# Scaling the one-hot instead of the gathered rows, and one wide comparison per batch, in the edge sums of a four-layer graph network

## The chip, the core and the metric

The kernel runs on one core of a Trainium2 chip. The metric is the device time of one execution in microseconds (us), as the median of three runs. A core has five engines with queues of their own: TensorE (PE; its weight loads are PEld), VectorE (DVE), ScalarE (ACT), GpSimd (POOL), and SyncE (SP), which issues plain transfers.

## The reference

The network has 3125 nodes with 256 features and 50,000 edges, sorted by `dst`. Each of four layers adds a graph part, an attention part and a routed feed-forward part to `x`. What matters here is the sum over edges, which occurs six times:

```python
# layer 0, by src: the same neighbours with two weights per edge
segment_sum(edge_weight[:, None]    * h[dst], src, 3125)
segment_sum(edge_weight_n2[:, None] * h[dst], src, 3125)
# layer 1, by dst
segment_sum(h[src], dst, 3125)
# layer 3, twice (W1 and W2): nodes to edges of the hypergraph, and back
m = segment_sum(xt[src], dst, 3125) * Binv[:, None]
out = segment_sum(m[dst], src, 3125) * Dinv[:, None]
```

Layer 2 takes a maximum over edges and an edge softmax, with code of their own.

## The kernel before

The nodes are split into 25 groups of 125 (`TP`). At the start the edges are sorted into 416 tiles (`ET_MAIN`) of 128 slots, such that all edges of a tile end in one group. For each slot a record holds the number of the other node, the place of the own node within its group (0 to 124) and, by source, the two weights; `edge_group` holds the group of each tile.

`sum_edges` (L419) goes over the tiles in Q = 104 batches of K = 4. For a batch `q`:

- GpSimd (L456) issues four indirect gathers, each of 128 rows of 256 f32, into `rows`, which has NB buffers: 4 in the weighted pass, 8 in the others. It waits until the buffer is free: in the weighted pass for `rows_scaled`, in the others for `summed`.
- VectorE's `choose` (L508) makes `pick`: for each tile a one-hot of 128 slots by 125 nodes, which compares the column number with the slot's place. It has four buffers.
- In the weighted pass alone, ScalarE's `scale` (L471) makes `scaled`: for each tile and each of the two weights (`words`), the 256 columns of `rows` times the slot's weight, eight instructions a batch. `scaled` has two buffers. ScalarE makes it as soon as the rows have landed and the buffer is free.
- TensorE's `add_up` (L486) multiplies: pick (stationary, 125 columns) times rows, or times the 512 columns of `scaled`, into PSUM. An f32 product is two matmul instructions with a weight load each, so a batch has eight.
- VectorE's `collect` (L516) adds each tile's 125 rows of PSUM to the rows of its group in `sums`. A drain follows each addition, and the last one signals `added`. The group's number must be in a register; `GroupNumbers` (L63) reads eight numbers for two batches, so every second `collect` starts with these register reads.

The order on each engine is written out by `run_slots` (L41): VectorE does `choose(q)`, then `collect(q-1)`, so the additions come one batch behind the picks. TensorE and ScalarE take one batch per slot. The loop is unrolled NB times, and the first two groups of NB batches are written out with constant addresses; behind them the addresses come from registers.

The six passes are layer 0 (`l0_edges`, by src, the weighted one), layer 1 (by dst, with `NodeOrder` beside it, which sorts records on ScalarE, TensorE and VectorE), and four of layer 3: two plain ones that also count edges (width 257), and two with attention work beside them (`MixTotals` in the third pass by dst, `MixRows` in the fourth by src), whose steps come in every fourth slot. Each pass is a block; the next starts when all engines are done.

`max_edges` of layer 2 (L1973) has a loop of the same kind. There VectorE's picks are already made by one comparison of 128x500 (L2125), and ScalarE scales 128x128 tiles (L2038).

Of the kernel before, what the change touches and what calls it, by code (L numbers as in the profile page):

```python
# [11 lines left out]
ALU = mybir.AluOpType  # L12
ACT = mybir.ActivationFunctionType
# [3 lines left out]
D = 256  # L17
TP = 125
# [122 lines left out]
class EdgeGroups:  # L141
# [7 lines left out]
    K, B = 8, 2  # L149
# [269 lines left out]
def sum_edges(core, name, table, records, edge_group, sums, words=(None,), counted=False, beside=None):  # L419

    nc = core.nc
    K, NB, NP = 4, 4 if words != (None,) else 8, 2
    Q = ET_MAIN // K
    weighted = words != (None,)
    nw = len(words)
    W = D + 1 if counted else D * nw
    assert not (counted and weighted)
    with ExitStack() as c:  # L430
        def sb(n, shape, dt=F32):
            return c.enter_context(nc.sbuf_tensor(f"{name}_{n}", shape, dt))

        def sem(n):
            return c.enter_context(nc.semaphore(f"{name}_{n}"))

        index = sb("index", [128, ET_MAIN], I32)
        rows = sb("rows", [128, NB, K, W if counted else D])
        if weighted:
            scaled = sb("scaled", [128, NP, K, W])  # L440
        pick = sb("pick", [128, 4, K, TP])
        psum = c.enter_context(nc.psum_tensor(f"{name}_psum", [128, NP, K, D if W == D else 512], F32))
        indexed, picked, rows_scaled, summed, added = (sem(n) for n in ("indexed", "picked", "rows_scaled", "summed", "added"))
        gathered = [core.software_dma_semaphore(f"{name}_gathered{b}") for b in range(NB)]
        rows_used = rows_scaled if weighted else summed
        if beside is not None:
            beside.allocate(c)
        block = c.enter_context(nc.Block())

        if beside is not None:  # L450
            @block.sync
            def _(sp):
                beside.sync(sp)

        @block.gpsimd
        def _(pool):  # L456
            pool.wait_ge(indexed, 1)
            for q in range(Q):
                if q >= NB:
                    pool.wait_ge(rows_used, q - (NB - 1))  # L460
                for t in range(q * K, (q + 1) * K):
                    nc.gpsimd.indirect_dma_start(  # L462
                        out=rows[:, q % NB, t % K, 0:D], out_offset=None, in_=table,
                        in_offset=bass.IndirectOffsetOnAxis(ap=index[:, t:t + 1].bitcast(U32), axis=0),
                    ).then_inc(gathered[q % NB], 16)

        @block.scalar
        def _(act):
            nc.scalar.copy(index[:], records[:, 0:ET_MAIN, 0]).then_inc(indexed, 1)

            def scale(q, j):  # L471
                act.wait_ge(gathered[j], (q - j) * (16 * K // NB) + 16 * K)
                reuse(act, summed, q, j, NP, NB)
                for k in range(K):
                    for i, word in enumerate(words):
                        ins = nc.scalar.activation(scaled[:, j % NP, k, i * D:(i + 1) * D], rows[:, j, k, :], ACT.Copy,  # L476
                                                   scale=records[:, bass.ds(q * K + k, 1), word])
                ins.then_inc(rows_scaled, 1)

            phases = ([(2, scale)] if weighted else []) + ([] if beside is None else beside.scalar_phases(act))  # L480
            if phases:
                run_slots(act, Q, NB, phases)

        @block.tensor
        def _(pe):
            def add_up(q, j):  # L486
                pe.wait_ge(picked, q + 1)
                if weighted:
                    pe.wait_ge(rows_scaled, q + 1)
                else:  # L490
                    pe.wait_ge(gathered[j], (q - j) * (16 * K // NB) + 16 * K)
                reuse(pe, added, q, j, NP, NB)
                for k in range(K):
                    source = scaled[:, j % NP, k, :] if weighted else rows[:, j, k, :]
                    ins = nc.tensor.matmul(psum[0:TP, j % NP, k, 0:W], pick[:, j % 4, k, :], source, start=True, stop=True)  # L495
                ins.then_inc(summed, 1)

            run_slots(pe, Q, NB, [(0, add_up)] + ([] if beside is None else beside.tensor_phases(pe)))

        @block.vector  # L500
        def _(dve):
            v = nc.vector
            v.memset(sums[:], 0.0)
            if counted:
                v.memset(rows[:, :, :, D:D + 1], 1.0)
            dve.drain()

            def choose(q, j):  # L508
                reuse(dve, summed, q, j, 4, NB)
                for k in range(K):  # L510
                    ins = v.tensor_scalar(pick[:, j % 4, k, :], core.col[:, 0:TP], records[:, bass.ds(q * K + k, 1), 1], None, ALU.is_equal)  # L511
                ins.then_inc(picked, 1)

            numbers = GroupNumbers(nc, edge_group, mybir.EngineType.DVE, K, 1)

            def collect(q, j):  # L516
                groups = numbers.of_batch(q, j)
                dve.wait_ge(summed, q + 1)
                for k in range(K):
                    total = sums[:, bass.ds(groups[k], 1), :]  # L520
                    v.tensor_tensor(total, total, psum[0:TP, j % NP, k, 0:W].unsqueeze(1), ALU.add)  # L521
                    last = dve.drain()
                last.then_inc(added, 1)

            run_slots(dve, Q, NB, [(0, choose), (1, collect)] + ([] if beside is None else beside.vector_phases(dve)))
            if beside is not None:
                beside.vector_end(dve)


def reuse(eng, sem, piece, j, buffers, unroll=U, each=1):  # L530


    back = next(i for i in range(1, unroll + 1) if ((j - i) % unroll) % buffers == j % buffers)
    if not (isinstance(piece, int) and piece < back):
        eng.wait_ge(sem, (piece - (back - 1)) * each)
# [2846 lines left out]
```

## Time and profile before

| | us |
|---|---|
| median of three runs | 8749.92 (8748.47 to 8749.94) |
| the profiled execution, own time | 8754.34 |
| its span | 8752.5 |
| PE busy | 5279.4 (60%) |
| VectorE busy | 4610.2 (53%) |
| GpSimd busy | 4306.5 (49%) |
| ScalarE busy | 2016.9 (23%) |

The span is the time from the first to the last instruction in the trace. Busy shares are means over many blocks, each with a limit of its own. The six passes of `sum_edges` are the largest of them: the weighted one takes the stretch from 941 to 1565 us of the span, layer 1's from 2207 to 2758, and layer 3's four those from 5952 to 6487, 6511 to 7046, 7122 to 7674 and 7698 to 8288.

### The profile page before, as it was taken

How to read it: one execution, taken by the hardware profiler on the slowest of the kernel's cores; microseconds unless marked ns; L12 is line 12 of the kernel's file. 1: busy time of each engine (PE TensorE's matmuls, PEld its weight loads, DVE VectorE, ACT ScalarE, POOL GpSimd, SP SyncE). 2: the span in 40 equal slices, each digit the busy share in tenths (PEclk: the TensorE clock that was granted, in tenths of full speed). 3: DMA queues.
4: the chain of work that ended last, by engine and by line, in shares of the span. 5: the costliest groups of instructions: out<-in, count | busy, mean ns of one | idle time of the engine just before them, and what ended most of it. 6: DMA issues, size and time to landing. Idle time of an engine off the chain costs nothing. (4 is left out here: it accounts for less than half of the span.)

```text
span 8752.5 us, 112798 instructions
## 1 busy us (share of the span) xinstructions
PE 5279.4 (60%) x23041; PEld 3707.5 (42%) x23042; DVE 4610.2 (53%) x12578; ACT 2016.9 (23%) x5790; POOL 4306.5 (49%) x4372
## 2 busy tenths in 40 slices
PE   2726677456787764787675644475555556656545
PEld 0104322346455532776464433363333334434434
DVE  8963566643664334777523543435545555555553
ACT  1002455233443212443334411130000000000012
POOL 4765566013673342664243720046767747767404
PEclk6967899768777856998786555596767777877758
DMA  0111233022332222222001000023343333433313
GB/s 11 4 22 26 69 89 88 8 81 80 104 104 60 55 61 67 84 83 59 4 12 21 9 3 0 32 82 98 105 101 105 105 84 104 99 100 103 77 44 108
DMA packets 324038, 558.10 MB, mean 64 GB/s; under 512 B 116962, under 2 KB 211684, under 8 KB 323428
## 3 DMA queue, kind: packets, MB, share of 16 engines
q0 software_dynamic: 190848, 444.00, 19.3%
q1 hardware_dynamic: 132964, 111.71, 4.7%
q8 instruction: 66, 1.08, 0.1%
q14 instruction: 160, 1.31, 0.0%
HBM read 483.88 MB, written 69.69 MB: 63 GB/s over the span
## 5 line engine op out<-in xcount | busy, mean ns | idle before, releaser
L495 PE MATMUL l_edges_psum<-l_edges_rows,l_edges_pick 128*125 128x256 f32 (+1 forms) x4160 | 1479.4, 517 | 974.3 <-DVE l_edges_pick L511 402.7
L495 PEld LDWEIGHTS l_edges_psum<-l_edges_rows,l_edges_pick 128*125 128x125 f32 x4160 | 1010.1, 254 | 1361.0 <-issue 706.2
L521 DVE TENSOR_TENSOR l_conv_sums<-l_conv_sums,l_edges_psum 125x257 f32 (+1 forms) x1664 | 701.2, 421 | 856.6 <-issue 520.3
L462 POOL DMA_INDIRECT l_edges_rows<-l_rows,l_edges_index x832 | 790.9, 951 | 505.1 <-issue 239.6
L462 POOL DMA_INDIRECT l_edges_rows<-l_table_edges,l_edges_index x832 | 793.2, 953 | 360.0 <-issue 242.0
L521 DVE TENSOR_TENSOR l_sums<-l_sums,l_edges_psum 125x512 f32 (+1 forms) x832 | 460.0, 553 | 376.1 <-issue 315.2
L199 POOL DMA_INDIRECT src_groups_record_slots<-src_groups_rec_s,src_groups_slot_s x400 | 518.3, 1296 | 217.8 <-issue 115.4
L2024 POOL DMA_INDIRECT l_edges_rows<-l_messages,l_edges_index x416 | 398.1, 957 | 333.9 <-PE l_edges_turned_p L2070 145.5
L495 PE MATMUL l_edges_psum<-l_edges_scaled,l_edges_pick 128*125 128x512 f32 x832 | 433.8, 677 | 188.0 <-DVE l_edges_pick L511 180.9
L462 POOL DMA_INDIRECT l_edges_rows<-l_table_nodes,l_edges_index x416 | 395.6, 951 | 216.7 <-issue 121.3
L462 POOL DMA_INDIRECT l_edges_rows<-l_table_mid,l_edges_index x416 | 396.1, 952 | 215.5 <-issue 122.5
L476 ACT ACTIVATE l_edges_scaled<-l_edges_rows,by_src_records 128x256 f32<-128x256 f32 x832 | 343.1, 494 | 270.7 <-PE l_edges_psum L495 259.2
L199 POOL DMA_INDIRECT gat_groups_record_slots<-gat_groups_rec_s,gat_groups_slot_s x256 | 254.6, 995 | 294.5 <-DMA gat_groups_rec_s<-gat_groups_rec 224.1
L2238 POOL DMA_INDIRECT l2f_gat_gathered_rows<-l2f_rows,l2f_edges_index x280 | 271.3, 969 | 215.3 <-DVE l2f_edges_index L2364 135.2
L2087 PE MATMUL l_edges_out_p<-l_edges_back_s,l_edges_pick 128*125 128x256 f32 x832 | 289.2, 440 | 128.3 <-DVEq L2138 127.2
L495 PEld LDWEIGHTS l_edges_psum<-l_edges_scaled,l_edges_pick 128*125 128x125 f32 x832 | 171.0, 213 | 450.4 <-issue 226.3
L511 DVE TENSOR_SCALAR l_edges_pick<-col,by_src_records 128x125 f32<-128x125 f32 x1248 | 282.6, 307 | 102.8 <-issue 85.8
L1059 POOL DMA_INDIRECT l2f_experts_rows<-l2f_normed,l2f_source_i x52 | 53.6, 1031 | 565.7 <-SPq L1034 545.1
L511 DVE TENSOR_SCALAR l_edges_pick<-col,by_dst_records 128x125 f32<-128x125 f32 x1248 | 281.5, 302 | 64.3 <-issue 59.0
L2119 DVE TENSOR_TENSOR_SCAN l_edges_scanned<-l_edges_break_s,l_edges_turned_p 128x512 f32<-128x512 f32 x208 | 242.5, 1208 | 50.9 <-issue 44.1
L287 PE MATMUL dst_groups_placed<-dst_groups_count 125*128 125x416 f16 x800 | 211.6, 348 | 88.0 <-DVE dst_groups_count L392 83.7
L392 DVE TENSOR_SCALAR dst_groups_count<-dst_groups_count,dst_groups_local,spare 125x128 f16<-125x128 f16 x800 | 260.8, 366 | 0.0
(980 smaller groups left out, 10785.6 us busy)
## 6 DMA issues: line engine op xcount, KB each, us to landing
l_edges_rows<-l_rows,l_edges_index POOLq DMA_INDIRECT x832, 2.7
l_edges_rows<-l_table_edges,l_edges_index POOLq DMA_INDIRECT x832, 2.8
l0f_e_w<-in_L_ffn_W SPq DMA_DIRECT2D x16, 512.0 KB, 9.9
l_edges_rows<-l_messages,l_edges_index POOLq DMA_INDIRECT x416, 2.7
l_edges_rows<-l_table_nodes,l_edges_index POOLq DMA_INDIRECT x416, 2.8
l_edges_rows<-l_table_mid,l_edges_index POOLq DMA_INDIRECT x416, 2.8
src_groups_record_slots<-src_groups_rec_s,src_groups_slot_s POOLq DMA_INDIRECT x400, 2.6
l_rows<-l_norm_out_s SPq DMA_DIRECT2D x50, 112.0 KB
```

What stands on the lines that cost most here:

```text
L199: self.core.nc.gpsimd.indirect_dma_start(out=self.record_slots, out_offset=bass.IndirectOffsetOnAxis(ap=self.slot_s[:, b, k:k + 1].bitcast ...
L287: ins = nc.tensor.matmul(placed[:, word, 0:et], part_hot[:, t % NB, word, :], tile_hot[:, t % NB, :], start=t == 0, stop=t == T - 1, skip_ ...
L392: ins = v.tensor_scalar(part_hot[:, t % NB, word, :], col_h[:, 0:128], part_f[:, t:t + 1], rec[:, t:t + 1, word], ALU.is_equal, ALU.mult)
L462: nc.gpsimd.indirect_dma_start(out=rows[:, q % NB, t % K, 0:D], out_offset=None, in_=table, in_offset=bass.IndirectOffsetOnAxis(ap=index[: ...
L476: ins = nc.scalar.activation(scaled[:, j % NP, k, i * D:(i + 1) * D], rows[:, j, k, :], ACT.Copy, scale=records[:, bass.ds(q * K + k, 1), ...
L495: ins = nc.tensor.matmul(psum[0:TP, j % NP, k, 0:W], pick[:, j % 4, k, :], source, start=True, stop=True)
L511: ins = v.tensor_scalar(pick[:, j % 4, k, :], core.col[:, 0:TP], records[:, bass.ds(q * K + k, 1), 1], None, ALU.is_equal)
L521: v.tensor_tensor(total, total, psum[0:TP, j % NP, k, 0:W].unsqueeze(1), ALU.add)
L2024: nc.gpsimd.indirect_dma_start(out=rows[:, q % NB, t % K, :], out_offset=None, in_=table, in_offset=bass.IndirectOffsetOnAxis(ap=index[:, ...
L2087: nc.tensor.matmul(out_p[0:TP, k, :], pick[:, j % 2, k, :], back_s[:, j % 2, k, :], start=True, stop=True)
L2119: ins = v.tensor_tensor_scan(scanned[:, j % 2, h, :], break_s[:, j % 2, :, :].rearrange("p k e -> p (k e)"), turned_p[:, h, :], -FAR, ALU. ...
L2238: nc.gpsimd.indirect_dma_start(out=gathered_rows[:, t, 0:20], out_offset=None, in_=table, in_offset=bass.IndirectOffsetOnAxis(ap=index[:, ...
```

## The change

In all passes, one VectorE comparison of 128x500 makes the four picks of a batch, with both operands broadcast, in place of four comparisons of 128x125 with a scalar operand.

In the weighted pass, ScalarE multiplies the pick (125 columns) by each of the two weights, where it multiplied the rows (256 columns). The result is the stationary operand, and the gathered rows are the moving one. So each tile has two products of 256 columns where it had one of 512. ScalarE now waits for the pick, TensorE for the scaled picks and for the gather, and GpSimd for the product before it fills a buffer again.

```diff
-            scaled = sb("scaled", [128, NP, K, W])
+            scaled = sb("scaled", [128, NP, K, nw, TP])
...
-                    pool.wait_ge(rows_used, q - (NB - 1))
+                    pool.wait_ge(summed, q - (NB - 1))
...
             def scale(q, j):
-                act.wait_ge(gathered[j], (q - j) * (16 * K // NB) + 16 * K)
+                act.wait_ge(picked, q + 1)
                 reuse(act, summed, q, j, NP, NB)
                 for k in range(K):
                     for i, word in enumerate(words):
-                        ins = nc.scalar.activation(scaled[:, j % NP, k, i * D:(i + 1) * D], rows[:, j, k, :], ACT.Copy,
+                        ins = nc.scalar.activation(scaled[:, j % NP, k, i, :], pick[:, j % 4, k, :], ACT.Copy,
                                                    scale=records[:, bass.ds(q * K + k, 1), word])
-                ins.then_inc(rows_scaled, 1)
-
-            phases = ([(2, scale)] if weighted else []) + ([] if beside is None else beside.scalar_phases(act))
+                ins.then_inc(picks_scaled, 1)
+
+            phases = ([(0, scale)] if weighted else []) + ([] if beside is None else beside.scalar_phases(act))
...
             def add_up(q, j):
-                pe.wait_ge(picked, q + 1)
-                if weighted:
-                    pe.wait_ge(rows_scaled, q + 1)
-                else:
-                    pe.wait_ge(gathered[j], (q - j) * (16 * K // NB) + 16 * K)
+                pe.wait_ge(picks_scaled if weighted else picked, q + 1)
+                pe.wait_ge(gathered[j], (q - j) * (16 * K // NB) + 16 * K)
                 reuse(pe, added, q, j, NP, NB)
                 for k in range(K):
-                    source = scaled[:, j % NP, k, :] if weighted else rows[:, j, k, :]
-                    ins = nc.tensor.matmul(psum[0:TP, j % NP, k, 0:W], pick[:, j % 4, k, :], source, start=True, stop=True)
+                    if not weighted:
+                        ins = nc.tensor.matmul(psum[0:TP, j % NP, k, 0:W], pick[:, j % 4, k, :], rows[:, j, k, :], start=True, stop=True)
+                    else:
+                        for i in range(nw):
+                            ins = nc.tensor.matmul(psum[0:TP, j % NP, k, i * D:(i + 1) * D], scaled[:, j % NP, k, i, :], rows[:, j, k, :],
+                                                   start=True, stop=True)
...
             def choose(q, j):
                 reuse(dve, summed, q, j, 4, NB)
-                for k in range(K):
-                    ins = v.tensor_scalar(pick[:, j % 4, k, :], core.col[:, 0:TP], records[:, bass.ds(q * K + k, 1), 1], None, ALU.is_equal)
-                ins.then_inc(picked, 1)
+                v.tensor_tensor(pick[:, j % 4, :, :], core.col[:, 0:TP].unsqueeze(1).broadcast_to([128, K, TP]),
+                                records[:, bass.ds(q * K, K), 1:2].broadcast_to([128, K, TP]), ALU.is_equal).then_inc(picked, 1)
```

## Rows read from the trace of the kernel before

**Rows 1.** Weighted pass: length, PE, PEld, DVE, ACT, POOL busy, clock, DMA share, GB/s.

```profile
930.00:1570.00 640.00, 444.46 (x871) 179.57 (x872) 392.20 (x853) 347.63 (x843) 395.11 (x416) 0.88 0.31 85
```

**Rows 2.** Gathers (GpSimd) of layer 1, plain, third, fourth pass: ns min/median/max, starts.

```profile
L462 POOL DMA_INDIRECT l_edges_rows<-l_rows,l_edges_index x416: 942/949/1265, 2207.2 to 2728.5; - x139
...
L462 POOL DMA_INDIRECT l_edges_rows<-l_table_nodes,l_edges_index x416: 942/949/1032, 5951.7 to 6472.8; - x139
...
L462 POOL DMA_INDIRECT l_edges_rows<-l_table_mid,l_edges_index x416: 942/949/1163, 7122.1 to 7643.8; - x139
...
L462 POOL DMA_INDIRECT l_edges_rows<-l_table_edges,l_edges_index x416: 942/949/1197, 7697.9 to 8237.6; - x139
```

**Rows 3.** Additions (VectorE) of the same four passes.

```profile
L521 DVE TENSOR_TENSOR l_sums<-l_sums,l_edges_psum x416: 400/421/423, 2219.8 to 2753.8; 125x256 f32 x139
...
L521 DVE TENSOR_TENSOR l_conv_sums<-l_conv_sums,l_edges_psum x416: 402/423/425, 5962.7 to 6487.0; 125x257 f32 x139
...
L521 DVE TENSOR_TENSOR l_conv_sums<-l_conv_sums,l_edges_psum x416: 404/422/424, 7134.4 to 7670.9; 125x256 f32 x139
...
L521 DVE TENSOR_TENSOR l_conv_sums<-l_conv_sums,l_edges_psum x416: 399/422/425, 7708.3 to 8283.2; 125x256 f32 x139
```

**Rows 4.** VectorE in order, weighted pass: start, length, instructions, [idle before, releaser].

```profile
1202.80 0.87 DVE L511 TENSOR_SCALAR l_edges_pick<-col,by_src_records 128x125 f32<-128x125 f32 x4 [0.27 <-issue]
1203.58 0.68 DVE L521 TENSOR_TENSOR l_sums<-l_sums,l_edges_psum 125x512 f32 x1
...
1207.54 0.93 DVE L511 TENSOR_SCALAR l_edges_pick<-col,by_src_records 128x125 f32<-128x125 f32 x4 [0.72 <-PE l_edges_psum L495]
1211.12 0.69 DVE L521 TENSOR_TENSOR l_sums<-l_sums,l_edges_psum 125x512 f32 x1 [2.65 <-issue]
...
1226.22 0.89 DVE L511 TENSOR_SCALAR l_edges_pick<-col,by_src_records 128x125 f32<-128x125 f32 x4 [0.27 <-issue]
```

**Rows 5.** VectorE in order, layer 3's fourth pass: picks four batches apart.

```profile
7902.92 0.87 DVE L511 TENSOR_SCALAR l_edges_pick<-col,by_src_records 128x125 f32<-128x125 f32 x4 [0.29 <-issue]
...
7925.82 0.87 DVE L511 TENSOR_SCALAR l_edges_pick<-col,by_src_records 128x125 f32<-128x125 f32 x4 [0.36 <-issue]
```

**Rows 6.** VectorE in order, unrolled head of the weighted pass.

```profile
964.00 0.87 DVE L511 TENSOR_SCALAR l_edges_pick<-col,by_src_records 128x125 f32<-128x125 f32 x4
967.11 0.69 DVE L521 TENSOR_TENSOR l_sums<-l_sums,l_edges_psum 125x512 f32 x1 [2.24 <-issue]
```

**Rows 7.** VectorE in order in max_edges: without, then with, register reads.

```profile
3805.09 0.65 DVE L2125 TENSOR_TENSOR l_edges_pick<-col,l_edges_last 128x500 f32<-128x500 f32 x1
3805.67 0.15 DVE L2133 TENSOR_SCALAR l_edges_absent<-l_edges_present_p 125x4 f32<-125x4 f32 x1
...
3809.26 2.33 DVE L2119 TENSOR_TENSOR_SCAN l_edges_scanned<-l_edges_break_s,l_edges_turned_p 128x512 f32<-128x512 f32 x2 [0.72 <-issue]
3811.51 0.66 DVE L2125 TENSOR_TENSOR l_edges_pick<-col,l_edges_last 128x500 f32<-128x500 f32 x1
3812.50 0.16 DVE L2133 TENSOR_SCALAR l_edges_absent<-l_edges_present_p 125x4 f32<-125x4 f32 x1 [0.33 <-issue]
```

**Rows 8.** Products in order: weighted pass, then a plain pass with one addition.

```profile
1203.72 3.70 PE L495 MATMUL l_edges_psum<-l_edges_scaled,l_edges_pick 128*125 128x512 f32 x8 [2.93 <-DVE l_edges_pick L511]
...
1215.66 8.80 PE L495 MATMUL l_edges_psum<-l_edges_scaled,l_edges_pick 128*125 128x512 f32 x16 [3.35 <-DVE l_edges_pick L511]
...
6199.35 3.54 PE L495 MATMUL l_edges_psum<-l_edges_rows,l_edges_pick 128*125 128x257 f32 x8 [3.04 <-DMA l_edges_rows<-l_table_nodes,l_edges_index]
...
6203.04 0.42 DVE L521 TENSOR_TENSOR l_conv_sums<-l_conv_sums,l_edges_psum 125x257 f32 x1 [0.23 <-PE l_edges_psum L495]
...
6204.41 1.97 PE L495 MATMUL l_edges_psum<-l_edges_rows,l_edges_pick 128*125 128x257 f32 x8 [1.53 <-issue]
```

**Rows 9.** ScalarE: one batch of scalings in order; the group of 128-column scalings.

```profile
1207.64 3.30 ACT L476 ACTIVATE l_edges_scaled<-l_edges_rows,by_src_records 128x256 f32<-128x256 f32 x8 [3.34 <-PE l_edges_psum L495]
...
L2038 ACT ACTIVATE l_edges_steps<-l_edges_step,l_edges_flag 128x128 bf16<-128x128 f32 x416 | 132.6, 392 | 10.2 <-DVEq L2108 10.2
```

More of the change, by code:

```diff
@@ L439, in sum_edges @@
         if weighted:
-            scaled = sb("scaled", [128, NP, K, W])
+            scaled = sb("scaled", [128, NP, K, nw, TP])
         pick = sb("pick", [128, 4, K, TP])
         psum = c.enter_context(nc.psum_tensor(f"{name}_psum", [128, NP, K, D if W == D else 512], F32))
-        indexed, picked, rows_scaled, summed, added = (sem(n) for n in ("indexed", "picked", "rows_scaled", "summed", "added"))
+        indexed, picked, picks_scaled, summed, added = (sem(n) for n in ("indexed", "picked", "picks_scaled", "summed", "added"))
         gathered = [core.software_dma_semaphore(f"{name}_gathered{b}") for b in range(NB)]
-        rows_used = rows_scaled if weighted else summed
         if beside is not None:
```

## The prediction

> **What bounds the kernel now.** The kernel is a chain of blocks, and the change touches one helper, sum_edges, which runs in six passes. I read four kinds of view. First the busy times of the weighted pass [rows 1]: no engine is full. GpSimd works 395 of 640 us, VectorE 392, TensorE 444, ScalarE 348. So each pass has to be read from its order of events.
>
> Second, the first and last gather, and the first and last addition, of each unweighted pass [rows 2, 3]. A pass without work beside it goes from its first gather at 5951.7 to its last addition at 6487.0, 535.3 us. Its 416 gathers start 1.256 us apart, 5.02 us for a batch of four, and the last addition comes 14.2 us behind the last gather: GpSimd sets this pass, and its twin (by source, same shape) too. The three passes with work beside them take longer: layer 1's 546.6, layer 3's third 548.8, its fourth 585.3 us. GpSimd has all but finished at its own rate in the first two (521.3 and 521.7 us from first to last gather), but the additions trail by 25.3 and 27.1 us, and by 45.6 us in the fourth. The rate of the additions, over 103 steps between batches, is 5.18, 5.21 and 5.58 us against GpSimd's 5.02. VectorE sets these three.
>
> Third, VectorE's order in the weighted pass [rows 4]: four picks, then (every second batch) a gap of 2.65 us in which it reads group numbers into registers, then four additions. The reader is to see that picks starting at 1202.80 come back in the same place of the four-batch loop at 1226.22: 23.4 us for four batches, 5.86 each, above GpSimd's 5.02. TensorE's products of the batch picked at 1202.80 begin at 1203.72 and take 3.70 us [rows 8], so they are over by 1207.4, while VectorE begins to add them at 1211.12. VectorE sets this pass, and products have some 3.7 us of slack. The same loop in the fourth pass of layer 3 [rows 5] takes 22.9 us, above 4 x 5.02.
>
> **The change, part by part.** *(a) One wide comparison for four.* Four picks take 0.87 us, and the next instruction starts 0.78 us after the first of them [rows 4]. The kernel has the wide form elsewhere: 128x500 f32 takes 0.65 us and the next VectorE instruction starts 0.58 us after it [rows 7]. In a batch without register reads that saves 0.78 - 0.58 = 0.2 us.
>
> In a batch with register reads the first addition comes 3.58 us after the first pick [rows 4]. In the unrolled head of the loop, where the picks' addresses are constants, it is 3.11 us [rows 6], with the same four picks. And behind two scans and a wide pick, the gap to the next instruction is only 0.33 us: 3.24 us from the first scan at 3809.26 to 3812.50 [rows 7]. So the queue lets the reads begin while instructions still execute; what counts is how long the picks take to issue. With one pick to issue instead of four I take 3.2 us, a saving of 0.4; the ends are 0.2 (0.87 - 0.65, if the reads did wait for the pick to finish) and 0.6 (just under the head's 3.11). Averaged over batches, 0.3 us (0.2 to 0.4).
>
> The Trainium skill ("VectorE: DVE Perf Modes", "Mode 2x_2P") says that an f32 tensor_scalar from SBUF streams at twice the rate of a tensor_tensor, which speaks against this edit. As an estimate from that page, 4x125 elements at the double rate stream in 0.26 us and 500 at the single rate in 0.52. The rows decide otherwise, as each narrow pick occupies 0.195 us whatever it streams.
>
> What this is worth per pass: layer 3's fourth pass is VectorE-bound throughout, and at 5.58 - 0.3 = 5.28 us a batch stays so. 88 loop batches x 0.3 = 26 us, and some 2 for the 16 batches in the unrolled head: **28 us** (20 to 37). Its third pass and layer 1's fall to about 4.9 us a batch, below GpSimd's 5.02, so they give back only what lies above the plain pass: 548.8 - 535.3 = 13.5 and 546.6 - 535.3 = 11.3. I take **12 and 10** (8 to 13, 7 to 11). The two plain passes gain only in their tails, **1 each** (0 to 2): GpSimd hides the rest, and were it faster they would gain the same 0.3 us a batch.
>
> *(b) Scaling the one-hot.* ScalarE's eight scalings now write 125 columns for 256. Eight old ones take 3.30 us [rows 9]. The nearest row, a scaled copy of 128 f32 columns, has 132.6 us for 416, 0.32 each [rows 9]; as its single duration is 0.39, four in 1.28 us are 0.295 apart, and eight take 7 x 0.295 + 0.39 = 2.45 us (not over 3.30). But now they wait for the pick, and the products wait for them. Before, ScalarE worked from the gathered rows, beside VectorE.
>
> TensorE now does 16 instructions of 256 columns for 8 of 512, with twice the weight loads. Eight of 257 columns take 1.97 us at full clock and 3.54 at half [rows 8], so 16 take 3.8 us (3.6 to 3.9) and 7.0 at half: the loads cost about 0.1 us over the old 3.70.
>
> The new chain from pick to first addition: 0.65 + 0.1 + 2.45 + 0.1 + 3.8 + 0.15 = 7.25 us, where a wait costs 0.05 to 0.13 (pick's end 1203.67 to product 1203.72, [rows 4, 8]) and the last is product's end 6202.89 to addition 6203.04 [rows 8]. After it come four additions and the way to the pick two batches later, 3.6 or 3.96 us (1203.58 to 1207.54 [rows 4]), say 3.7. One such ring carries two batches: 10.95 us, 21.9 for four. VectorE alone needs 23.4 - 2 x 0.2 - 2 x 0.4 = 22.2. So at full clock the two are level and the loop takes 22.2.
>
> The slack is gone, though. Today TensorE falls to half clock for part of about one batch in a loop: 16 instructions in 8.80 us where two batches take 7.40 [rows 8], after an idle stretch of 3.35 us; the stretch of 2.93 us before 1203.72 did not do it. That 1.4 us is absorbed now and would be exposed. With the chain lengthened by ScalarE and products placed later, idle stretches should be about 2.9 us: half a loop, 11.1, less the products of two batches, 7.6, and the short gap between them, 0.6. So I expect it in 7 of 10 loops: 1.0 us. Loop 23.2, against 23.4: -0.2 x 24 = -5 us. The head of the pass loses 2.5 us, as ScalarE's first batch no longer lies ahead of the first pick, and in the unrolled head, where VectorE's reads are shorter already [rows 6] and the ring decides, another 3. Sum of (b) with the pick's saving in this pass: **0 us** (-25 if the half clock hardly occurs, +40 if the scalings cost 0.1 us each more or it occurs twice a loop).
>
> *(c) GpSimd's wait* is moved from the scaling to the product. Nothing else is queued behind it. It may gather batch q once q-4 is multiplied, four batches, some 22 us, ahead of its turn, for 5.0 us of gathers: free. Without that cover it would cost up to 5.0 us a batch.
>
> Sum: -28 - 12 - 10 - 2 + 0 = **-52 us**. The profiled execution took 8754.3 us, 1.8 of it around the span of 8752.5; the median of the runs is 8749.9. So 8702 against the former and **8698 us** for the median.
>
> **The rivals.** *R1, slower: the ring of the weighted pass at half clock.* If TensorE's stretches stay at half clock, the products take 7.0 us, the ring 14.15, four batches 28.3: (28.3 - 23.4) x 26 = +127, in all 8750 + 127 - 52 = 8825 us. It ends slower from 2.7 us a loop (0.2% or 17.5 us, plus 52, over 26 loops), or nearly two exposed half-clock batches. For it: the unweighted passes start many products at half clock (3.54 us at 6199.35 after 3.04 us idle). Against it: the weighted pass's granted clock is 0.88 [rows 1], and a batch that lasts 7 us leaves no idle stretch behind it. The Trainium skill ("TensorE: Matmul & The Clock Gate", "HAM oscillation") has idle gaps bring the half clock back in such kernels; the trace agrees with 3.35 us of idleness before 1215.66. Partial form, a loop of 24.8 (+35 us): 8733.
>
> *R2, hidden: GpSimd sets all unweighted passes.* Then only (b) counts, 8748 us. For it: the plain passes. Against it: additions trail by 45.6 us, and the fourth pass is 50 us over the plain one.
>
> *R3, the weighted pass gains too:* no exposed half clock, loop 22.2 or less: -31 + 5, in all 8672 us.
>
> *R4, the wide comparison streams at half the rate of the narrow ones, by that page's rule.* Then it adds about 0.26 us a batch in the four VectorE-set passes: 4 x 104 x 0.26 = 108 us, 8858. The 0.65 us row speaks against it.
>
> **How the numbers follow.** Forecast 0.60; R3 0.16; R1 partial (weighted +30 to +70) 0.11, in full 0.05; R2 0.06; R4 0.02. What a measurement of this kernel can tell from no change is 0.2%, 17.5 us, so 8732.4 to 8767.4. Faster: 0.60 + 0.16 + half of R1's partial form, 0.82. Same: the other half and R2, 0.11. Slower: 0.07. The range runs from R3 with the upper ends of (a), 8664, to the partial R1, 8740: it leaves out R2, full R1, R4 and some of partial R1, under 0.2. The forecast's own range is 8675 to 8725.
>
> **What would show it.** Right: wide picks of 0.65 to 0.67 us; first addition 3.2 us after the pick in register-read batches; fourth pass near 557 us, third pass and layer 1's near 536; additions trailing the last gather by under 20 us there; eight scalings in 2.45 us; in the weighted pass, additions that wait for TensorE, and a loop near 23.2 us. Wrong: 3.6 us still between pick and addition (the reads wait for something else), or a loop of the weighted pass over 25 us, where its additions wait 1.5 us or more on most batches.

## The result, and the profile after

The changed kernel takes 8826.2 us (median of six runs, 8820.8 to 8832.0), the kernel before 8749.2 (8746.4 to 8754.1): a ratio of 1.0088, with an interval of 1.0075 to 1.0101. It is 77 us slower, where 52 us faster were forecast. The profiled execution has a span of 8822.5 us, 70.0 longer than before.

The first and last gather, and the first and last addition, of each pass say where the 70 us lie (the same view as [rows 2, 3], GpSimd's row ahead of VectorE's; the weighted pass comes first, then layer 1's, the first plain one, the third and the fourth of layer 3).

```profile
L461 POOL DMA_INDIRECT l_edges_rows<-l_rows,l_edges_index x416: 940/946/1327, 938.5 to 1632.8; - x139
L520 DVE TENSOR_TENSOR l_sums<-l_sums,l_edges_psum x416: 679/687/690, 960.3 to 1658.8; 125x512 f32 x139
...
L461 POOL DMA_INDIRECT l_edges_rows<-l_rows,l_edges_index x416: 942/946/1438, 2301.9 to 2829.2; - x139
...
L520 DVE TENSOR_TENSOR l_sums<-l_sums,l_edges_psum x416: 406/421/423, 2314.6 to 2843.8; 125x256 f32 x139
...
L461 POOL DMA_INDIRECT l_edges_rows<-l_table_nodes,l_edges_index x416: 942/946/1452, 6039.2 to 6568.1; - x139
...
L520 DVE TENSOR_TENSOR l_conv_sums<-l_conv_sums,l_edges_psum x416: 414/423/425, 6050.0 to 6583.3; 125x257 f32 x139
...
L461 POOL DMA_INDIRECT l_edges_rows<-l_table_mid,l_edges_index x416: 942/946/1447, 7227.3 to 7756.3; - x139
L520 DVE TENSOR_TENSOR l_conv_sums<-l_conv_sums,l_edges_psum x416: 406/422/424, 7240.0 to 7771.0; 125x256 f32 x139
...
L461 POOL DMA_INDIRECT l_edges_rows<-l_table_edges,l_edges_index x416: 942/947/1452, 7797.7 to 8329.4; - x139
L520 DVE TENSOR_TENSOR l_conv_sums<-l_conv_sums,l_edges_psum x416: 406/422/424, 7808.3 to 8353.1; 125x256 f32 x139
```

First gather to last addition, before and after:

| pass | before | after | difference | forecast |
|---|---|---|---|---|
| weighted | 623.9 | 720.3 | +96.4 | 0 |
| layer 1 | 546.6 | 541.9 | -4.7 | -10 |
| plain, by dst | 535.3 | 544.1 | +8.8 | -1 |
| plain, by src | 534.7 | 542.9 | +8.2 | -1 |
| third | 548.8 | 543.7 | -5.1 | -12 |
| fourth | 585.3 | 555.4 | -29.9 | -28 |

The weighted pass of the kernel before runs from the first start of the first row to the last start of the second:

```profile
L462 POOL DMA_INDIRECT l_edges_rows<-l_rows,l_edges_index x416: 941/949/1024, 940.7 to 1532.0; - x139
L521 DVE TENSOR_TENSOR l_sums<-l_sums,l_edges_psum x416: 666/687/690, 960.6 to 1564.6; 125x512 f32 x139
```

The differences add up to +73.7; the rest of the kernel gives 3.7 back. The weighted pass alone is more than the whole loss. What its additions waited for is in the summary of that line, before and then after (what ended the idle time before them: us, times).

```profile
its engine sat idle before it (us, times) until:
  issue: 180.3, 360
  PE l_edges_psum L495: 16.8, 5
```

```profile
its engine sat idle before it (us, times) until:
  PE l_edges_psum L494: 250.8, 52
  issue: 69.4, 319
```

Before, VectorE waited for the products five times in the pass; now in every second batch, 4.8 us each. One loop in order, after the change (start, length, engine, instructions, [idle before, releaser]):

```profile
1199.70 0.68 DVE L510 TENSOR_TENSOR l_edges_pick<-col,by_src_records 128x500 f32<-128x500 f32 x1 [0.26 <-issue]
...
1209.20 0.68 DVE L510 TENSOR_TENSOR l_edges_pick<-col,by_src_records 128x500 f32<-128x500 f32 x1 [0.26 <-PE l_edges_psum L494]
...
1210.03 2.42 ACT L475 ACTIVATE l_edges_scaled<-l_edges_pick,by_src_records 128x125 f32<-128x125 f32 x8 [7.07 <-DVE l_edges_pick L510]
...
1212.51 10.10 PE L494 MATMUL l_edges_psum<-l_edges_rows,l_edges_scaled 128*125 128x256 f32 x32 [3.53 <-ACT l_edges_scaled L475]
...
1213.64 0.68 DVE L510 TENSOR_TENSOR l_edges_pick<-col,by_src_records 128x500 f32<-128x500 f32 x1 [0.60 <-issue]
...
1219.31 0.69 DVE L520 TENSOR_TENSOR l_sums<-l_sums,l_edges_psum 125x512 f32 x1 [4.99 <-PE l_edges_psum L494]
1219.42 0.94 POOL L461 DMA_INDIRECT l_edges_rows<-l_rows,l_edges_index  x1 [3.73 <-PE l_edges_psum L494]
...
1222.91 0.68 DVE L510 TENSOR_TENSOR l_edges_pick<-col,by_src_records 128x500 f32<-128x500 f32 x1 [0.34 <-PE l_edges_psum L494]
...
1227.01 0.68 DVE L510 TENSOR_TENSOR l_edges_pick<-col,by_src_records 128x500 f32<-128x500 f32 x1 [0.26 <-issue]
```

The ring can be followed with a finger. Pick at 1209.20, scalings from 1210.03 to 1212.45, products of that batch from 1212.51, its first addition at 1219.31, four additions, and the pick two batches later at 1222.91: 13.7 us for two batches. TensorE had stood still for 3.53 us when the products began, and their first batch took some 6.4 us (10.10 less the 3.7 of a batch at full clock [rows 8]). The second batch, whose scalings ended at 1216.96, follows at once. Four batches take 27.3 us (1199.70 to 1227.01) against 23.4 before [rows 4]. Rival R1 had 28.3.

The granted clock of the same stretch, first of before, then of after (columns as in [rows 1]):

```profile
1000.00:1450.00 450.00, 316.65 (x612) 124.67 (x610) 278.09 (x616) 255.04 (x619) 296.15 (x313) 0.91 0.32 91
```

```profile
1000.00:1450.00 450.00, 329.52 (x1072) 259.21 (x1071) 227.32 (x335) 163.10 (x539) 266.09 (x268) 0.77 0.28 78
```

Within one turn of the ring the profile grants half clock from 1211.64 to 1218.47, so from 0.87 us before the products begin to the middle of the pair, and full clock from there to 1225.29 (the column after the five engines):

```profile
1211.64:1218.47 6.83, 5.96 (x14) 4.71 (x15) 1.92 (x3) 3.24 (x11) 3.13 (x4) 0.50 0.29 88
1218.47:1225.29 6.82, 4.13 (x19) 3.25 (x18) 4.80 (x8) 1.55 (x6) 4.65 (x5) 1.00 0.25 66
```

The same kernel also ran its ring at full clock for a while, early in the pass, and left it. TensorE in order:

```profile
1055.54 3.72 PE L494 MATMUL l_edges_psum<-l_edges_rows,l_edges_scaled 128*125 128x256 f32 x16 [2.86 <-ACT l_edges_scaled L475]
...
1066.70 3.72 PE L494 MATMUL l_edges_psum<-l_edges_rows,l_edges_scaled 128*125 128x256 f32 x16 [2.69 <-ACT l_edges_scaled L475]
...
1077.56 8.86 PE L494 MATMUL l_edges_psum<-l_edges_rows,l_edges_scaled 128*125 128x256 f32 x32 [2.88 <-ACT l_edges_scaled L475]
1090.03 9.90 PE L494 MATMUL l_edges_psum<-l_edges_rows,l_edges_scaled 128*125 128x256 f32 x32 [3.61 <-ACT l_edges_scaled L475]
```

The first three pairs begin 11.2 and 10.9 us apart, as forecast for full clock. Then one pair takes 8.86 us, and from 1090 to 1640 us every pair takes 9.9 to 10.1 us, after an idle stretch of 3.5 to 3.6.

### The profile page after: what moved, and what is told of

Read it like the earlier page. It is cut to its first block and busy times, and to the rows that moved or that the text cites. A ratio compares the mean times of both kernels' runs of the same rounds, so it can differ in the third digit from the quotient of the medians.

```text
span 8822.5 us, 110958 instructions
## 1 busy us (share of the span) xinstructions
PE 5303.1 (60%) x23763; PEld 3923.6 (44%) x23874; DVE 4481.9 (51%) x10706; ACT 1925.4 (22%) x5790; POOL 4355.1 (49%) x4372
## 5 line engine op out<-in xcount | busy, mean ns | idle before, releaser
L491 PE MATMUL l_edges_psum<-l_edges_rows,l_edges_pick 128*125 128x256 f32 (+1 forms) x4160 | 1459.5, 512 | 1060.6 <-issue 565.5
L461 POOL DMA_INDIRECT l_edges_rows<-l_rows,l_edges_index x832 | 813.9, 978 | 590.0 <-issue 231.2
L494 PE MATMUL l_edges_psum<-l_edges_rows,l_edges_scaled 128*125 128x256 f32 x1664 | 517.9, 485 | 202.8 <-ACT l_edges_scaled L475 202.6
L494 PEld LDWEIGHTS l_edges_psum<-l_edges_rows,l_edges_scaled 128*125 128x125 f32 x1664 | 408.0, 249 | 312.7 <-ACT l_edges_scaled L475 213.1
L475 ACT ACTIVATE l_edges_scaled<-l_edges_pick,by_src_records 128x125 f32<-128x125 f32 x832 | 252.1, 386 | 459.1 <-DVE l_edges_pick L510 459.1
L510 DVE TENSOR_TENSOR l_edges_pick<-col,by_src_records 128x500 f32<-128x500 f32 x312 | 212.6, 682 | 97.4 <-issue 75.6
L510 DVE TENSOR_TENSOR l_edges_pick<-col,by_dst_records 128x500 f32<-128x500 f32 x312 | 212.2, 681 | 61.8 <-issue 51.8
```

Source lines behind the costliest of these rows:

```text
L461: nc.gpsimd.indirect_dma_start(out=rows[:, q % NB, t % K, 0:D], out_offset=None, in_=table, in_offset=bass.IndirectOffsetOnAxis(ap=index[: ...
L475: ins = nc.scalar.activation(scaled[:, j % NP, k, i, :], pick[:, j % 4, k, :], ACT.Copy, scale=records[:, bass.ds(q * K + k, 1), word])
L494: ins = nc.tensor.matmul(psum[0:TP, j % NP, k, i * D:(i + 1) * D], scaled[:, j % NP, k, i, :], rows[:, j, k, :], start=True, stop=True)
L510: v.tensor_tensor(pick[:, j % 4, :, :], core.col[:, 0:TP].unsqueeze(1).broadcast_to([128, K, TP]), records[:, bass.ds(q * K, K), 1:2].broa ...
```

## The experiments

Three theories stood at the start. The first splits the loss by edit: the wide comparison gains alone, the scaled one-hot loses alone. The second says why the one-hot loses: the ring pick, scaling, product, addition, whose products begin at half clock after each idle stretch. Its rival blames the doubled instructions and weight loads. A further question came from the plain passes, which lost 8 us each. For them one theory was contention between the wide comparison and GpSimd's gathers. The kernel before took 8750.8 us beside the first four experiments and 8743.7 beside the last four.

**Each edit alone.** `e1_wide_only` makes the picks with one comparison in all passes, and scales the rows as before:

```diff
-                for k in range(K):
-                    ins = v.tensor_scalar(pick[:, j % 4, k, :], core.col[:, 0:TP], records[:, bass.ds(q * K + k, 1), 1], None, ALU.is_equal)
-                ins.then_inc(picked, 1)
+                v.tensor_tensor(pick[:, j % 4, :, :], core.col[:, 0:TP].unsqueeze(1).broadcast_to([128, K, TP]),
+                                records[:, bass.ds(q * K, K), 1:2].broadcast_to([128, K, TP]), ALU.is_equal).then_inc(picked, 1)
```

> The kernel before with the wide comparison alone; the gathered rows are still what is scaled. Theory A (the loss of the change is the weighted pass's ring from pick over scaling and products back to the pick, whose products run at half clock; the wide comparison for itself shortens VectorE's turn by 0.3 us a batch, but holds up a gather of GpSimd that begins beside it): weighted pass, first gather to last addition, from 624 to about 597 us; layer 3's fourth pass from 585 to about 555; layer 1's and the third 5 us shorter; each plain pass 9 us longer; in all 8700 us (8685 to 8715). Rival B (the wide comparison is the loss, since it delays gathers in the weighted pass too): weighted pass longer than 624 us, in all over 8750.

Measured: 8690.9 us, ratio 0.9933 (0.9917 to 0.9950). Its weighted pass, by its first gather at 936.6 and the last addition of the row below, takes 585.0 us, 38.9 less than before, with 0.94 as the clock from 1000 to 1450:

```profile
L520 DVE TENSOR_TENSOR l_sums<-l_sums,l_edges_psum x416: 673/687/690, 956.4 to 1521.6; 125x512 f32 x139
```

`e2_scaled_onehot_only` is the reverse: all of the change but this, with the four narrow comparisons kept.

> The changed kernel with four narrow comparisons in place of the wide one in all passes; the one-hot is scaled. Theory A: the ring of the weighted pass is 0.2 us longer for two batches than with the wide pick (13.9 for 13.7), so the weighted pass takes about 730 us; the five unweighted passes return to the times of before; in all 8855 us (8840 to 8870). Rival B: weighted pass near 624, in all near 8750.

Measured: 8838.8 us, ratio 1.0108 (1.0091 to 1.0125). The weighted pass takes 715.5 us (+91.6), at a clock of 0.77; the expectation had 730. A pick at 1202.44 comes back in the same place at 1229.74: four batches take 27.3 us here too, although the four narrow picks are 0.2 us longer. The plain pass's gathers take 520.1 us from first to last, as in the kernel before. So the loss is the scaled one-hot's, and the plain passes' share is the wide comparison's.

**The idle stretch filled.** `e3_filled_idle` is the changed kernel. Ahead of the wait for every second batch, TensorE multiplies zeros four times (eight instructions) into the PSUM tile that the batch's real products then overwrite. The wait for that tile to be free (`reuse`) therefore comes first.

```diff
+                reuse(pe, added, q, j, NP, NB)
+                if weighted and j % 2 == 1:
+                    for _ in range(4):
+                        nc.tensor.matmul(psum[0:TP, j % NP, 0, 0:D], core.ident[:, 0:TP], core.wide_zeros[:, 0:D], start=True, stop=True)
                 pe.wait_ge(picks_scaled if weighted else picked, q + 1)
                 pe.wait_ge(gathered[j], (q - j) * (16 * K // NB) + 16 * K)
-                reuse(pe, added, q, j, NP, NB)
```

> The changed kernel, with four extra f32 products of 256 columns of zeros (eight instructions) on TensorE in the weighted pass ahead of every second batch, where TensorE now sits idle for 3.5 us waiting for the scaled picks; their result is overwritten. Theory A: the products after them run at full clock, the ring falls from 13.7 to 11 to 11.5 us for two batches, the weighted pass from 720 to about 600 to 620, in all 8720 us (8700 to 8750), though TensorE has more to do. Rival C (twice the weight loads and instructions, or GpSimd's wait for the products, make the pass slow): the extra work changes nothing or costs up to 1.7 us for two batches, in all 8826 to 8910.

Measured: 8696.7 us, ratio 0.9943 (0.9926 to 0.9959), some 130 us below the changed kernel, with more work. The weighted pass takes 587.4 us (600 to 620 were expected) at a clock of 1.00. Its loop in order, from pick to pick 1299.76 to 1321.62, is 21.9 us:

```profile
1299.76 0.68 DVE L513 TENSOR_TENSOR l_edges_pick<-col,by_src_records 128x500 f32<-128x500 f32 x1 [0.59 <-issue]
...
1303.22 3.71 PE L497 MATMUL l_edges_psum<-l_edges_rows,l_edges_scaled 128*125 128x256 f32 x16 [0.87 <-ACT l_edges_scaled L475]
...
1306.77 1.89 PE L489 MATMUL l_edges_psum<-wide_zeros,ident 128*125 128x256 f32 x8
...
1309.80 3.72 PE L497 MATMUL l_edges_psum<-l_edges_rows,l_edges_scaled 128*125 128x256 f32 x16 [1.14 <-ACT l_edges_scaled L475]
...
1321.62 0.68 DVE L513 TENSOR_TENSOR l_edges_pick<-col,by_src_records 128x500 f32<-128x500 f32 x1 [0.59 <-issue]
```

All products take 3.71 or 3.72 us. Two batches take 7.42 where they took 10.10, 2.68 less, and twice that is 5.4 us, just what the loop lost (27.3 - 21.9). So the half clock is the whole difference, and the ring at full clock is level with VectorE, whose loop in `e1_wide_only` takes 21.8 us as well (picks at 1199.02 and 1220.85).

**The additions one batch later.** `e4_add_two_behind` is the changed kernel with `collect` two batches behind `choose` in the weighted pass, so that products have a batch more of slack:

```diff
-            numbers = GroupNumbers(nc, edge_group, mybir.EngineType.DVE, K, 1)
+            behind = 2 if weighted else 1
+            numbers = GroupNumbers(nc, edge_group, mybir.EngineType.DVE, K, behind)
...
-            run_slots(dve, Q, NB, [(0, choose), (1, collect)] + ([] if beside is None else beside.vector_phases(dve)))
+            run_slots(dve, Q, NB, [(0, choose), (behind, collect)] + ([] if beside is None else beside.vector_phases(dve)))
```

> The changed kernel, where in the weighted pass VectorE adds the products two batches behind its picks, for one. Pick and addition are then a whole VectorE turn (5.5 us) further apart. Theory A: the ring no longer sets the pass, not even at half clock for one of two batches; VectorE does, with 22.2 us for four batches: weighted pass about 600 us, in all 8720 (8700 to 8745). Rival C (TensorE's own work, 16 instructions a batch, is what takes the time): unchanged, 8826.

Measured: 8702.0 us, ratio 0.9944 (0.9928 to 0.9961). The weighted pass takes 583.1 us. TensorE still falls to half clock (0.90 as the mean from 1000 to 1450), and two batches still take 8.83 us after an idle stretch:

```profile
1206.57 8.83 PE L494 MATMUL l_edges_psum<-l_edges_rows,l_edges_scaled 128*125 128x256 f32 x32 [1.92 <-DVEq L522]
...
1214.30 0.69 DVE L521 TENSOR_TENSOR l_sums<-l_sums,l_edges_psum 125x512 f32 x1 [2.52 <-issue]
```

But the addition at 1214.30 waits for no product, only for its register reads. Two different cures, a full clock and more slack, give the same pass within 5 us. Where the products are hidden, the half clock costs the pass nothing.

This trace also shows that the length of the idle stretch does not decide alone whether half clock follows. Two batches take 8.83 us after 1.92 us, and again after 2.25; a batch after 3.29 us is at full clock:

```profile
1217.65 8.83 PE L494 MATMUL l_edges_psum<-l_edges_rows,l_edges_scaled 128*125 128x256 f32 x32 [2.25 <-DVEq L522]
...
1239.52 3.72 PE L494 MATMUL l_edges_psum<-l_edges_rows,l_edges_scaled 128*125 128x256 f32 x16 [3.29 <-DVEq L522]
```

**The chain without the change.** `e6_scaling_waits_for_pick` is the kernel before, in which ScalarE waits for the pick too, though it still scales the rows:

```diff
             def scale(q, j):
+                act.wait_ge(picked, q + 1)
                 act.wait_ge(gathered[j], (q - j) * (16 * K // NB) + 16 * K)
...
-            phases = ([(2, scale)] if weighted else []) + ([] if beside is None else beside.scalar_phases(act))
+            phases = ([(0, scale)] if weighted else []) + ([] if beside is None else beside.scalar_phases(act))
```

> The kernel before with one change: ScalarE scales the gathered rows of a batch only after VectorE has picked for it, as it must in the changed kernel. Products, columns and picks are those of before. Theory A (the ring is the loss): 0.87 + 0.1 + 3.3 + 0.1 + 6.7 at half clock + 0.15 + 3.7 = 14.9 us for two batches, weighted pass 775 us (620 before), in all 8900 us (8870 to 8915). Rival C (the twofold weight loads and instructions are the loss): weighted pass unchanged, 8750.

Measured, one run: 8851.1 us. The weighted pass takes 729.7 us, 9.4 above the changed kernel's, with eight instructions of 512 columns a batch. So the wait for the pick makes the loss without any scaled one-hot. The expected size (775) was too high. After an idle stretch of 4.75 us the first batch takes some 5.1 us (8.80 less 3.70), against 6.4 in the changed kernel:

```profile
1303.17 8.80 PE L496 MATMUL l_edges_psum<-l_edges_scaled,l_edges_pick 128*125 128x512 f32 x16 [4.75 <-ACT l_edges_scaled L477]
...
1308.69 0.69 DVE L522 TENSOR_TENSOR l_sums<-l_sums,l_edges_psum 125x512 f32 x1 [4.30 <-PE l_edges_psum L496]
```

How much of a batch runs at half clock is not fixed by the length of the stretch before it: 8.80 us after 4.75 here, 10.10 after 3.53 in the changed kernel. The granted clock shows where the difference lies. Here it falls at 1303.62, when the products have begun, and is back at full 3.41 us later:

```profile
1303.62:1307.03 3.41, 3.41 (x5) 1.32 (x4) 0.77 (x4) 2.33 (x6) 2.55 (x3) 0.50 0.26 77
```

In the changed kernel it falls before they begin and stays down for 6.83 us. What puts the fall there, and so the share of the products at half clock, stays open. Four batches take 27.0 us here (picks at 1303.50 and 1330.53) and 27.3 in the two kernels with the scaled one-hot, although the parts of their rings differ. So the length of the loop is not simply the sum of the ring's parts with a fixed price for the half clock.

**The doubled instructions without the chain.** `e8_split_products_only` is the kernel before, with two products of 256 columns for one of 512:

```diff
-                    source = scaled[:, j % NP, k, :] if weighted else rows[:, j, k, :]
-                    ins = nc.tensor.matmul(psum[0:TP, j % NP, k, 0:W], pick[:, j % 4, k, :], source, start=True, stop=True)
+                    if not weighted:
...
+                        for i in range(nw):
+                            ins = nc.tensor.matmul(psum[0:TP, j % NP, k, i * D:(i + 1) * D], pick[:, j % 4, k, :],
+                                                   scaled[:, j % NP, k, i * D:(i + 1) * D], start=True, stop=True)
```

> The kernel before with one change: in the weighted pass each product of 512 columns is made as two of 256, with the pick loaded for each, so 16 instructions and weight loads a batch as in the changed kernel, but the rows are scaled and ScalarE works ahead. Theory A: the products take 3.8 us a batch for 3.7, hidden behind VectorE; weighted pass 624 us (620 to 630), in all 8750. Rival C (they are the loss): weighted pass 700 us or more, 8830.

Measured, one run: 8741.1 us, 2.6 below the kernel before. The weighted pass takes 624.5 us against 623.9, and sixteen products 3.71 to 3.72 us against 3.70 for eight [rows 8]. The doubled instructions and weight loads cost nothing that this pass shows, and that rival is out.

**The plain passes.** From first to last start, the gathers of the plain pass took 521.1 us before [rows 2] and 528.9 after. The longest of them rose from 1032 ns [rows 2] to 1452. Gathers and picks of the changed kernel's plain pass in order:

```profile
6306.81 0.95 POOL L461 DMA_INDIRECT l_edges_rows<-l_table_nodes,l_edges_index  x1 [0.30 <-issue]
6307.07 0.68 DVE L510 TENSOR_TENSOR l_edges_pick<-col,by_dst_records 128x500 f32<-128x500 f32 x1 [0.26 <-issue]
...
6312.62 0.68 DVE L510 TENSOR_TENSOR l_edges_pick<-col,by_dst_records 128x500 f32<-128x500 f32 x1 [0.26 <-issue]
6313.06 1.05 POOL L461 DMA_INDIRECT l_edges_rows<-l_table_nodes,l_edges_index  x1 [0.30 <-issue]
...
6333.22 0.68 DVE L510 TENSOR_TENSOR l_edges_pick<-col,by_dst_records 128x500 f32<-128x500 f32 x1 [0.34 <-issue]
6333.27 1.45 POOL L461 DMA_INDIRECT l_edges_rows<-l_table_nodes,l_edges_index  x1 [0.30 <-issue]
```

A gather that began before the pick takes 0.95 us, and so does one that starts at the same moment (both at 6128.60). One that starts 0.05 us or more behind the pick's start takes longer, by about what is left of the pick less 0.13 us: 0.10 us more with 0.24 left, and 0.50 more with 0.63 left. An addition does nothing of the kind: the gather at 1219.42 above begins with 0.58 us of an addition of 0.69 left and takes 0.94. That addition reads one of its operands from PSUM.

`e5_wide_but_plain` is `e1_wide_only` with narrow comparisons in the two plain (`counted`) passes, where VectorE is not the bound:

```diff
             def choose(q, j):
                 reuse(dve, summed, q, j, 4, NB)
+                if counted:
+                    for k in range(K):
+                        ins = v.tensor_scalar(pick[:, j % 4, k, :], core.col[:, 0:TP], records[:, bass.ds(q * K + k, 1), 1], None, ALU.is_equal)
+                    ins.then_inc(picked, 1)
+                    return
```

> The kernel before (rows are scaled) with the wide comparison in the weighted pass and in the three passes with work beside them, and the narrow ones in layer 3's two plain passes, which GpSimd sets. Theory A (the wide comparison holds up gathers by some 8 us a pass where GpSimd is the limit): 16 to 18 us less than with the wide one everywhere, in all 8674 us (8665 to 8685). Rival D (the plain passes were longer for another reason): 8691, as with the wide one everywhere.

Measured: 8664.9 us (8656.1 to 8671.5), ratio 0.9908 (0.9892 to 0.9925), the fastest of all, 26 below `e1_wide_only`, or 19 when each is taken against the kernel before beside it; 16 to 18 were expected. The plain pass's last addition, in `e1_wide_only` and then here, with first gathers at 5904.9 and 5905.7:

```profile
L520 DVE TENSOR_TENSOR l_conv_sums<-l_conv_sums,l_edges_psum x416: 414/423/425, 5915.6 to 6451.5; 125x257 f32 x139
```

```profile
L525 DVE TENSOR_TENSOR l_conv_sums<-l_conv_sums,l_edges_psum x416: 404/423/425, 5916.7 to 6440.3; 125x257 f32 x139
```

That is 546.6 us against 534.6, and the second plain pass takes 534.1 us for 546.2. The gathers take 520.0 us again, the longest 1047 ns.

`e7_four_two_operand_picks` asks whether it is the second operand or the length of a single instruction that holds the gathers. It is the kernel before with four comparisons of 128x125, each with two tensor operands:

```diff
                 for k in range(K):
-                    ins = v.tensor_scalar(pick[:, j % 4, k, :], core.col[:, 0:TP], records[:, bass.ds(q * K + k, 1), 1], None, ALU.is_equal)
+                    ins = v.tensor_tensor(pick[:, j % 4, k:k + 1, :], core.col[:, 0:TP].unsqueeze(1).broadcast_to([128, 1, TP]),
+                                          records[:, bass.ds(q * K + k, 1), 1:2].broadcast_to([128, 1, TP]), ALU.is_equal)
```

> Rows are scaled; the four picks of a batch are four comparisons of 128x125 with two tensor operands, for one of 128x500 with two tensor operands or four with a scalar operand. It asks what holds up the gathers. Theory A1 (a gather that begins beside a two-operand comparison waits for the end of that instruction, so its length decides): gathers last 1.1 us at most, plain passes 521 to 523 us from first to last gather. Rival A2 (the kind decides, and back-to-back ones hold the gather as one): up to 1.45 us, 529 us.

Measured, one run: 8744.5 us. Plain gathers take 520.2 us, the longest 1083 ns, and the fourth pass 585.4 us as before. The four picks take 0.88 us, as the scalar ones do:

```profile
6194.96 0.88 DVE L511 TENSOR_TENSOR l_edges_pick<-col,by_dst_records 128x125 f32<-128x125 f32 x4 [0.27 <-issue]
```

So two tensor operands hold gathers for no more than one short instruction at a time, and they are not special in that: in the kernel before, a gather that starts at 6114.94, among four picks with a scalar operand, takes 1.03 us. What costs is the 0.68 us of a single instruction. A comparison of that length with a scalar operand was not run.

The Trainium skill ("SBUF — State Buffer", "SBUF: two separate sides") says that VectorE and GpSimd share a pair of ports as an exclusive lock. A VectorE instruction with two inputs in SBUF needs it against a GpSimd instruction that reads SBUF; whichever starts first keeps it for its whole length, and the other blocks. The rows agree where the pick starts first: the gather begun at 6333.27 is 0.50 us late, and the delay grows with what is left of the pick. They do not agree where the gather starts first: the pick at 6307.07 begins 0.26 us into a gather and takes its usual 0.68 us. For this kernel the measurement decides.

## Why the prediction was wrong, step by step

**(b), the failed step.** The prediction put the ring of the weighted pass at 10.95 us for two batches and granted the half clock 1.0 us a loop, because idle stretches "should be about 2.9 us". The parts of the ring were right: scalings 2.42 us (2.45 forecast), sixteen products 3.71 (3.8), pick to scaling 0.83 (0.75), and level with VectorE at full clock (`e3_filled_idle`, 21.9 us against 22.2). The idle stretch was right only for a ring that already runs at full clock: in `e3_filled_idle` the real products end at 1303.22 + 3.71 = 1306.93 and the next ones start at 1309.80, 2.87 us later, with only the filler between. It is also what the changed kernel shows at 1055.54 and 1066.70, with 2.86 and 2.69 us. It is not what the ring settles at. Once a first batch runs at half clock, the second is ready before it ends, the gap between the two closes, and the stretch behind them becomes the way from the first batch's end to the next pair (some 7.3 us) less the 3.7 us of the second: 3.6 us, as the 3.53 before 1212.51. So a half clock lengthens the stretch behind it, and from 1090 us on both return in every pair. That the longer stretch is what brings the half clock back is argued, not shown: in `e4_add_two_behind` it came after 1.92 us and stayed away after 3.29. The loss is 2.68 us twice a loop, 5.4 us, where 1.0 was allowed, and the loop takes 27.3 us for 23.2.

The prediction also took a stretch of 2.9 us for harmless from one row, the 2.93 us before 1203.72. The same trace of before has two batches in 8.72 us, after 2.72 us, at 1274.13.

The argument against R1, that "a batch that lasts 7 us leaves no idle stretch behind it", failed for the same reason: two batches follow each other, and the second is at full clock. R1 was in the main the mechanism that happened, and its 8825 us is the measured time by luck in part: its loop was 1.0 us too long and its pass 31 us (+127 against +96), which made up for as much that was missing in four other passes. The Trainium skill ("TensorE: Matmul & The Clock Gate", "HAM oscillation") tells of loops in which waits bring the half clock back in every turn. By that rule the pass oscillates, and the trace agrees: half clock from 1211.64 and full from 1218.47, with 0.77 as the mean from 1000 to 1450.

**(a), right in the pass where VectorE stays the bound.** A wide pick takes 0.68 us (0.65 to 0.67 forecast), a first addition with register reads comes 3.1 us after the pick (3.2), and the fourth pass lost 29.9 us (28). In the weighted pass with rows scaled, `e1_wide_only` gained 38.9 us where 0.3 us a batch gave 31.

**(a), mis-sized where GpSimd is the bound.** Its rate in the plain pass was taken as unchanged. Its gathers took 528.9 us for 521.1, so the plain passes lost 8.8 and 8.2 us instead of gaining 1 each, and the third pass and layer 1's, which now end 14.7 and 14.6 us behind their last gather and so hang on GpSimd, gained 5.1 and 4.7 instead of 12 and 10. That is 31 us against the forecast in these four. No row that the prediction read shows the contention, but its trace has it: `max_edges` has wide picks already, and one of its gathers takes 1.41 us for the usual 0.95.

```profile
3495.40 0.65 DVE L2125 TENSOR_TENSOR l_edges_pick<-col,l_edges_last 128x500 f32<-128x500 f32 x1
3495.47 1.41 POOL L2024 DMA_INDIRECT l_edges_rows<-l_messages,l_edges_index  x1 [0.30 <-issue]
```

So before a comparison is made wide, look at the gathers beside one that is wide.

**(c), GpSimd's wait, right.** GpSimd waited 172.5 us for TensorE in the weighted pass, but because the ring was slow: in `e3_filled_idle` and `e4_add_two_behind`, with that same wait, the pass is as short as `e1_wide_only`'s.

So the scaled one-hot brought nothing even at full clock (583 to 587 us against 585.0): it relieved ScalarE, which was not the bound. What R3 had the weighted pass gain would all have been the comparison's.

## What to carry to other kernels

Before work that waits on nothing but its input is moved behind another engine's result, write down the ring it joins and work it out with the idle stretch that follows from the half-clock ring as well as from the full-clock one. If the ring is tight, hang the consumer one batch further back (`e4_add_two_behind`), or leave the work where it was. Fuse VectorE instructions only in stages that VectorE sets; where GpSimd's indirect transfers set the end, short instructions hold them up less (longest gather 1047 ns for 1442).

## What the runs showed of the hardware that was not expected

- More work made the kernel faster: 1.89 us of products of zeros in every second batch took the weighted pass from 720.3 to 587.4 us and its clock from 0.77 to 1.00.
- A VectorE comparison of two tensors, 0.68 us long, prolongs a gather that starts 0.05 us or more behind its start, from 0.95 to as much as 1.45 us; four of 0.2 us each leave the longest at 1083 ns. Over a plain pass this costs 8 to 12 us. An addition of the same length with one operand in PSUM prolongs none: the one at 1219.42 takes 0.94 us.
- The same ring ran with pairs 10.9 to 11.2 us apart at full clock (1055.54 to 1077.56) and 13.7 us apart from then on. Half clock came after idle stretches of 1.92 and 2.25 us in `e4_add_two_behind`, and not after one of 3.29.
- Doubling TensorE's weight loads at the same number of streamed columns cost 0.01 to 0.02 us in 3.70.
- Four narrow comparisons take 0.87 us with a scalar operand and 0.88 with two tensors: at 125 columns the form of the operands makes no difference that these rows show.
